# Two groups of value products in one round of the second attention, and both projections in the round between

**Profile.** How to read it: one execution, slowest core, us unless ns; L and a number is a source line. 1 busy time by engine, 2 the same in 40 slices (tenths; PEclk the granted TensorE clock), 3 DMA queues, 4 the chain that set the end, 5 groups by cost and what they waited for, 6 DMA issues and landing times.

```text
span 120.8 us, 2459 instructions; the slowest of 8 cores (118.8 to 120.8 us)
## 1 busy us (share of the span) xinstructions
PE 103.0 (85%) x885; PEld 86.7 (72%) x885; DVE 82.0 (68%) x207; ACT 78.3 (65%) x202; POOL 65.3 (54%) x88
## 2 busy tenths in 40 slices
PE   0026999968787989799999999959999999999991
PEld 0016989857565867587997988859869777696990
DVE  5629784789678767578959296999677674667002
ACT  3447999995978588737990397989587481004800
POOL 8300639937958457136997079965676464024000
DMA  3999996998600000000000000000000000000001
GB/s 98 155 309 310 328 343 110 282 342 200 256 0 0 5 0 0 5 0 3 0 0 0 5 0 3 0 5 0 0 3 5 0 0 0 0 0 5 0 0 65
DMA packets 3020, 8.57 MB, mean 71 GB/s; under 512 B 320, under 2 KB 1600, under 8 KB 3008
## 3 DMA queue, kind: packets, MB, share of 16 engines
q1 hardware_dynamic: 3008, 8.42, 23.7%
HBM read 8.22 MB, written 0.20 MB: 70 GB/s over the span
## 4 chain that ended last, share of the span: by engine, by line
PE 57%; ACT 19%; DVE 9%; DMA 5%; POOL 3%; issue 3%; SPq 1%; DVEq 0%; ACTq 0%
PE bank L364 10%; ACT rel_part L646 8%; PE bank L396 6%; PE bank L275 6%; DMA wqkv<-in_wqkv 5%; PE bank L965 5%; PE bank L523 5%; PE bank L950 5%; PE bank L761 4%; PE bank L936 4%; PE bank L943 3%; PE bank L283 3%; ACT Q1W L991 2%; ACT QK_part L819 2%; PE bank L778 2%
## 5 line engine op out<-in xcount | busy, mean ns | idle before, releaser
L508 POOL TENSOR_TENSOR probs<-probs,rsum 112x448 f32<-112x448 f32 (+2 forms) x30 | 25.0, 846 | 13.5 <-DVE rsum L971 7.9
L467 ACT ACTIVATE probs<-bank,nmax 112x224 f32<-112x224 f32 (+1 forms) x48 | 21.6, 469 | 4.3 <-DVE nmax L454 4.3
L454 DVE TENSOR_REDUCE nmax<-bank 112x2 f32<-112x448 f32 (+2 forms) x30 | 17.5, 599 | 2.7 <-PE bank L943 2.5
L653 DVE TENSOR_TENSOR rel<-bank,rel_part 64x384 fp32r<-64x384 f32 x16 | 8.9, 556 | 4.0 <-ACT rel_part L646 3.6
L290 ACT CAST xnH<-bank 128x256 fp32r<-128x256 f32 x6 | 2.2, 374 | 13.3 <-PE bank L283 13.2
L646 ACT ACTIVATE rel_part<-bank,pack 64x384 fp32r<-64x384 f32 x16 | 10.0, 626 | 0.9 <-PE bank L621 0.6
L467 ACT ACTIVATION_READ_ACCUMULATOR probs<-bank,nmax 112x1 f32 (+1 forms) x48 | 10.2, 213 | 0.0
L488 ACT COPY PT<-bank 112x448 f32<-112x448 f32 (+1 forms) x10 | 5.6, 557 | 7.1 <-PE bank L950 4.3
L231 POOL TENSOR_TENSOR lnrs<-lnag,mhalf 128x1 f32<-128x1 f32 x6 | 3.5, 590 | 11.7 <-DVE lnag L226 11.6
L283 PE MATMUL bank<-pack,xhat 128*128 128x128 f32 x16 | 4.5, 357 | 5.8 <-DVE xhat L313 5.8
L488 DVE COPY PT<-bank 128x512 f32<-128x512 f32 (+1 forms) x14 | 9.0, 651 | 0.3 <-PE bank L761 0.2
(11 more groups left out here) (172 smaller groups left out, 325.2 us busy)
## 6 DMA issues: line engine op xcount, KB each, us to landing
fc<-in_fc SPq DMA_DIRECT2D x2, 768.0 KB, 14.5
fc<-in_fc SPq DMA_DIRECT2D x2, 576.0 KB, 19.5
wk<-in_wk SPq DMA_DIRECT2D x1, 768.0 KB, 11.3
wq<-in_wq SPq DMA_DIRECT2D x1, 768.0 KB, 12.9
hot_whole<-in_hot SPq DMA_DIRECT2D x1, 672.0 KB, 7.2
wqkv<-in_wqkv SPq DMA_DIRECT2D x3, 192.0 KB, 6.1
wv<-in_wv SPq DMA_DIRECT2D x1, 576.0 KB, 14.2
wo<-in_wo SPq DMA_DIRECT2D x1, 576.0 KB, 20.1
```

Of the source, the lines that this page charges most:

```text
L454: nc.vector.tensor_reduce(nmax[0:view.shape[0], u % RING, 0:view.shape[1]], view, AX.X, ALU.max, negate=True)\
L467: nc.scalar.activation(probs[u % PROBS][0:rows, t, 0:cols], view[:, t, :], ACT.Exp, bias=nmax[0:rows, u % RING, t:t + 1], accum_out=esum[0 ...
L508: nc.gpsimd.tensor_tensor(view, view, scale.broadcast_to(list(view.shape)), ALU.mult).then_inc(self.scaled, 1)
L653: nc.vector.tensor_tensor(dst, src, part, ALU.subtract).then_inc(self.rel_mix, 1)
```

**Timings so far.**

| what | before |
|---|---|
| time, median of 3 runs | 121.43 us (121.35 to 121.92) |
| the profiled execution's own time | 122.61 us |
| span in the profile, slowest core | 120.8 us (all cores 118.8 to 120.8) |
| granted TensorE clock, all cores | 0.998 to 1.0 of full speed |
| TensorE matmul (PE) busy | 103.0 us (85%) |
| VectorE (DVE) / ScalarE (ACT) / GpSimd (POOL) busy | 82.0 / 78.3 / 65.3 us |
| the chain that ended last, TensorE's share | 57% of the span |
| rounds of the second attention | 84.70 to 106.84 us of the span |

**Task.**

```python
xn = _layernorm(x)                                # per position, C = 192
q, k, v = xn @ wq + bq, xn @ wk + bk, xn @ wv + bv # each (256, 12 * 48)
logits = einsum('thd,Thd->htT', q, k) / sqrt(48)
logits += bias_h[..., :, None] + bias_w[..., None, :]   # q times relative positions
attn = softmax(logits, axis=-1)                   # 12 x 256 x 256
out = einsum('htT,Thd->thd', attn, v).reshape(256, 576) @ wo + bo
x2 = x + out
return x2 + gelu(_layernorm(x2) @ w1 + b1) @ w2 + b2
```

**Patch.** In the second attention the value products move from one group a round, one round after the group's transposes, to groups 0 and 1 in round 2, groups 2 and 3 in round 4, group 4 in round 5 and group 5 behind the last round. Groups 0 and 1 are projected in round 3, groups 2 and 3 in round 5, groups 4 and 5 at the end. A pair of groups shares the bank O_BANK, one in each half, and one VectorE instruction adds the bias to both. PT1 has eight buffers where it had four. The first attention takes the new form of the tables with the order that it had.

```diff
--- before.py
+++ after.py
@@ -56,6 +56,7 @@
 D1 = 48
 PAIRS = HEADS // 2
 LPB = 4
+PROBS1 = 8
 RELS = H // LPB
 
 
@@ -172,7 +173,7 @@
         rel1 = sb("rel1", [P, PAIRS, T], F32R)
         rel1_part = sb("rel1_part", [P, PAIRS, T], F32R)
         V1 = sb("V1", [P, NT, HEADS, HALF])
-        PT1 = sb("PT1", [P, 4, 2, T])
+        PT1 = sb("PT1", [P, PROBS1, 2, T])
         AO1 = sb("AO1", [P, PAIRS, T])
         hT = sb("hT", [P, NM, T])
 
@@ -493,12 +494,13 @@
                     if self.pt_before(u + 1, engine):
                         pe.wait_ge(self.pt[engine], self.pt_before(u + 1, engine))
 
-            def pe_values(self, pe, g):
-                if g == 0:
+            def pe_values(self, pe, groups):
+                if groups[0] == 0:
                     pe.wait_ge(self.v_out, self.v_products)
-                if g and self.values_bank(g) is self.values_bank(g - 1):
-                    pe.wait_ge(self.ao, g)
-                self.values(pe, g).then_inc(self.pv, 1)
+                elif self.values_bank(groups[0]) is O_BANK:
+                    pe.wait_ge(self.ao, groups[0])
+                for g in groups:
+                    self.values(pe, g).then_inc(self.pv, 1)
 
             def pool_run(self, pool):
 
@@ -510,10 +512,16 @@
             def values_bank(self, g):
                 return O_BANK
 
-            def dve_values(self, dve, g):
-                dve.wait_ge(self.pv, g + 1)
-
-                nc.vector.tensor_scalar(self.attended[:, g, :], self.values_bank(g)[:, 0:T], pcol(f"vb{self.l}", g), None, ALU.add).then_inc(self.ao, 1)
+            def dve_values(self, dve, groups):
+                g, n = groups[0], len(groups)
+                dve.wait_ge(self.pv, g + n)
+                if n == 1:
+                    nc.vector.tensor_scalar(self.attended[:, g, :], self.values_bank(g)[:, 0:T], pcol(f"vb{self.l}", g), None, ALU.add)\
+                      .then_inc(self.ao, 1)
+                    return
+                bias = PACK[f"vb{self.l}"].start + g
+                nc.vector.tensor_tensor(self.attended[:, g:g + n, :], O_BANK[:].rearrange("p (n q) -> p n q", n=n),
+                                        pack[:, bias:bias + n].unsqueeze(2).broadcast_to([P, n, T]), ALU.add).then_inc(self.ao, n)
 
             def pe_project(self, pe, g):
 
@@ -528,10 +536,6 @@
             def dve_add(self, dve, t):
                 dve.wait_ge(self.y, 1)
                 nc.vector.tensor_tensor(x[:, t, :], Y_BANK[:, t * C:(t + 1) * C], x[:, t, :], ALU.add).then_inc(self.done, 1)
-
-            def ended(self, p):
-
-                return [self.ends[u] for u in (2 * p, 2 * p + 1) if u in self.ends]
 
             def pe_run(self, pe):
                 n = len(self.units) // 2
@@ -543,15 +547,13 @@
                         self.pe_scores(pe, p + RING // 2)
                     self.pe_transpose(pe, 2 * p)
                     self.pe_transpose(pe, 2 * p + 1)
-                    for g in self.ended(p - self.project_after):
+                    for g in self.project_in.get(p, ()):
                         self.pe_project(pe, g)
-                    for g in self.ended(p - 1):
-                        self.pe_values(pe, g)
-                for g in self.ended(n - 1):
-                    self.pe_values(pe, g)
-                for p in range(n - self.project_after, n):
-                    for g in self.ended(p):
-                        self.pe_project(pe, g)
+                    if p in self.values_in:
+                        self.pe_values(pe, self.values_in[p])
+                self.pe_values(pe, self.values_in[n])
+                for g in self.project_in[n]:
+                    self.pe_project(pe, g)
 
             def act_run(self, act):
                 n, ahead = len(self.units), self.ahead
@@ -586,10 +588,9 @@
                             self.copy_probs(dve, u, nc.vector.tensor_copy)
                         if more and u % 2 == 0:
                             self.dve_reciprocals(dve, 2 * p + RING)
-                    for g in self.ended(p - 1):
-                        self.dve_values(dve, g)
-                for g in self.ended(n - 1):
-                    self.dve_values(dve, g)
+                    if p in self.values_in:
+                        self.dve_values(dve, self.values_in[p])
+                self.dve_values(dve, self.values_in[n])
 
 
             FRONT = (("k", 0), ("k", 1), ("k", 2), ("r", 0), ("r", 1), ("r", 2), ("r", 3), ("k", 3), ("k", 4), ("k", 5))
@@ -684,11 +685,11 @@
                 for g in range(NG0):
                     units += [("main", GH0 * g + j) for j in range(GH0)] + [("rem", 2 * g + j) for j in range(2)]
                 super().__init__(0, units, done[0])
-                self.ends = {self.group_units(g)[-1]: g for g in range(NG0)}
                 self.attended, self.out_weight, self.v_products = AO0, wproj0, 3
+                self.values_in, self.project_in = {3: (0,), 6: (1,), 9: (2,)}, {4: (0,), 7: (1,), 9: (2,)}
                 self.v_before = (0, 1)
 
-                self.ahead, self.project_after = 3, 2
+                self.ahead = 3
                 self.q_part, self.q_done, self.k_part, self.k_out = (sem("a0_" + k) for k in
                                                                      ("q_part", "q_done", "k_part", "k_out"))
                 self.xgath, self.gath = sem("a0_xgather"), sem("a0_gather")
@@ -893,10 +894,10 @@
             def __init__(self):
                 self.norm = Norm(2, lambda t: (done[1], t + 1))
                 super().__init__(1, list(range(HEADS)), done[2])
-                self.ends = {self.group_units(g)[-1]: g for g in range(PAIRS)}
                 self.attended, self.out_weight, self.v_products = AO1, wo1, 4
+                self.values_in, self.project_in = {2: (0, 1), 4: (2, 3), 5: (4,), 6: (5,)}, {3: (0, 1), 5: (2, 3), 6: (4, 5)}
                 self.v_before = (1, 2)
-                self.ahead, self.project_after = 3, 2
+                self.ahead = 3
                 self.q_out, self.q_done, self.q_low = (sem(n) for n in ("a1_q_out", "a1_q_done", "a1_q_low"))
                 self.k_high, self.k_out = sem("a1_k_high"), sem("a1_k_out")
                 self.window, self.tables, self.table_done, self.rel_order = H, rel1_table, table1_done, "l n g"
@@ -920,7 +921,7 @@
                 return range(2 * g, 2 * g + 2)
 
             def values_before(self, u):
-                return u // 2 - 1
+                return (u - PROBS1) // 2 + 1
 
             def scores(self, pe, g):
                 dst = self.score_view(2 * g), self.score_view(2 * g + 1)
@@ -952,7 +953,7 @@
                 return mm
 
             def pt_views(self, u):
-                return PT1[:, u % 4, :, :].rearrange("p k q -> p (k q)"), self.pt_bank(u)[:, 0:2 * T]
+                return PT1[:, u % PROBS1, :, :].rearrange("p k q -> p (k q)"), self.pt_bank(u)[:, 0:2 * T]
 
             def values_bank(self, g):
 
@@ -960,10 +961,11 @@
 
             def values(self, pe, g):
                 self.pe_copied(pe, self.group_units(g)[-1])
+                at = T * int(g in (1, 3))
                 for kc in range(2):
                     for j in range(2):
-                        mm = nc.tensor.matmul(self.values_bank(g)[HALF * j:HALF * (j + 1), 0:T], V1[:, kc, 2 * g + j, :],
-                                              PT1[:, (2 * g + j) % 4, kc, :], start=(kc == 0), stop=(kc == 1))
+                        mm = nc.tensor.matmul(self.values_bank(g)[HALF * j:HALF * (j + 1), at:at + T], V1[:, kc, 2 * g + j, :],
+                                              PT1[:, (2 * g + j) % PROBS1, kc, :], start=(kc == 0), stop=(kc == 1))
                 return mm
 
             def dve_reciprocals(self, dve, u):
```

**Estimate beforehand.** The prediction took TensorE to bound the kernel where the change acts. Two new value pairings save 0.28 us and new waits cost nothing, so 121.43 - 0.28 = 121.15 us, range 120.75 to 121.65.

**After the run.** Run time stayed within half a per cent, down by 0.46%.

| what | before | after |
|---|---|---|
| time, median of 12 runs each, measured in turn | 121.88 us (121.35 to 122.6) | 121.31 us (121.05 to 121.9) |
| ratio to before | | 0.9954, 95% interval 0.9933 to 0.9976 |
| the profiled execution's own time | 122.61 us | 121.41 us |
| span in the profile, slowest core (all cores) | 120.8 us (118.8 to 120.8) | 119.6 us (118.6 to 119.6) |
| matmul busy | 103.0 us | 103.0 us |

The time fell by 0.46%, 0.57 us, with an interval of 0.29 to 0.82 us. The last line of the table is the stretch from the end of the value weights' products (the x20 piece of the chain) to the end of the last projection (the start of the next x12 piece). It repeats within 0.03 us from core to core, so it tells differences that the time, which spreads over more than 1 us, cannot.

The account below looks back on a forecast made before the run.

Parts of the forecast that it names:

- TensorE sets the time, and its products only change order: Where the change acts, the chain is TensorE's pieces alone, 84.70 to 106.84 us; no product fewer, only instructions reordered.
- Pairing values saves 0.14 us a pair, 0.28 us in all: Second attention: a value group takes 1.01 us alone, two in a row 1.88; two new pairings save 0.28 us.
- Only the way into the values was counted: Second attention: the saving, 0.28 us, was taken from value pieces alone, 1.01 us single against 1.88 us paired.
- The 1.51 us of the last two projections read as partly a wait for the last bias add: End of the rounds: one projection takes 0.65 us, the last two 1.51, including the wait for the last bias add.
- Counting nothing for pairing projections: Projections on TensorE: 0.65 us alone, 1.51 for two at the end with a wait included, so no saving was counted.
- The paired bias add just fits between values and projections: Before projections 2 and 3: the 0.7 us add fits beside two transposes of about 1 us; no wait expected.
- VectorE, which the prediction held to be worth nothing: Beside TensorE: two saved VectorE instructions, 0.48 us each against one of 0.7 us, are off the path.
- The scores move up without waiting for the exponentials: After round 1: scores start at 89.83 instead of 90.85 us, with unit 5's exponentials some 0.7 us ahead; no wait.
- the exponential that the prediction named: Unit 5's last exponential, needed by the next scores: began at 88.61 us, took 0.49, some 0.7 us ahead.
- The outcome on the other side: Early scores or transposes wait for ScalarE and GpSimd, paired add late: about 1 us, 122.1 us; slower by over 0.5%: 0.09.

**Why the prediction was right, and which of its steps were off.**

**The main cause.** TensorE works through the rounds of the second attention with next to no waiting for another engine, and its value products are the only ones there on a 128*64 tile, between products on other tiles. Entering them costs about 0.15 us and leaving them 0.15 us for transposes and 0.20 us for projections. The change makes three visits to that tile out of five, and so saves two ways in and one way out to transposes, some 0.46 us; the other way out that it saves, to scores, cost nothing more than they pay anyway. That, less 0.11 us of a new wait, is the 0.35 us by which the rounds became shorter (22.13 to 21.78 us on the median core), inside the 0.29 to 0.82 us by which the time fell.

It is shown from several sides. With all value products on the full tile, in the old order, a single group took 0.86 us and a pair 1.73, so nothing was left that pairing could save, and the rounds took 21.29 us in spite of two new waits; that kernel has four value instructions a group in place of eight and leaves out the second head of each, so it alone would not tell the tile from the number of instructions. With the values cut in two around each projection, all on the tiles they had, the rounds took 23.50 us and the kernel 1.05% more, while a projection put between two halves of the transposes, all three on the full tile, cost nothing in the round where its bias add was early: 2.54 us split, 2.53 unsplit (two later projections of that kernel ran into their adds, and its rounds took 22.84 us). With eight buffers for the transposed probabilities in place of four, and nothing else changed, the rounds took 22.12 us, and the time did not change.

How far the rounds explain the time, over all kernels (change of the rounds against 22.13 us, as a share of the median of before in the same comparison, beside the measured ratio less one):

| kernel | rounds, us | share | measured |
|---|---|---|---|
| the change | 21.78 | -0.29% | -0.46% |
| eight buffers alone | 22.12 | 0.0% | +0.06% |
| first pair a round later | 22.24 | +0.09% | +0.08% |
| values split by projections | 23.50 | +1.13% | +1.05% |
| transposes split by projections | 22.84 | +0.58% | +0.60% |
| the change with two narrow adds | 21.67 | -0.38% | -0.40% |
| values on the full tile | 21.29 | -0.69% | -0.78% |

**TensorE sets the time, and its products only change order: right.** Matmul busy time is 103.0 us before and after, and no piece of another engine entered the chain in the rounds.

**Pairing values saves 0.14 us a pair, 0.28 us in all: right, a little low.** A single group takes 1.02 us by the starts of its neighbours, a pair 1.88, so two pairs saved 0.32 us.

**Only the way into the values was counted: the missing term.** The prediction took the saving from the length of the value pieces alone. The transposes of round 4 stood behind values before and took 1.02 us; behind the projections they take 0.87. That is 0.15 us more, and it could have been read from the old chain, where the transposes behind values took 1.02 to 1.03 us and those behind scores 0.87. The kernel with the value products of the first pair of groups, and their projections, a round later puts these transposes behind values again, and they took 1.02 us again.

**The 1.51 us of the last two projections read as partly a wait for the last bias add: wrong for the kernel before, but by little.** A single projection put behind half a group of values, its add long done, took 0.85 us where behind transposes it takes 0.65. The 0.20 us is the way out of the 128*64 tile, and it explains all but 0.01 us of 1.51 against 1.30. The last add of the kernel before stood close behind it:

```profile
105.38 0.49 DVE L516 TENSOR_SCALAR AO<-bank,pack 128x256 f32<-128x256 f32 x1 [0.38 <-PE bank L965]
```

It ended at 105.87, and the second of the two projections went on from there without a visible break: by the trace its four instructions and the three ahead of them start 0.16 to 0.17 us apart. In the full-tile kernel, where the way out is gone, the same wait came forward: the two projections took 1.49 us, 0.19 of it for the last add, which ended 0.13 us ahead of the second. So the turn and the add both stand at about 1.5 us here: to take away the turn alone gained 0.02 us on this piece, and the wait for the add alone is worth 0.01 us by the starts above.

Counting nothing for pairing projections was right: two in a row behind transposes take 1.30 us, twice 0.65.

**The paired bias add just fits between values and projections: wrong by 0.11 us.** Its length was well taken (0.69 us measured, 0.7 estimated), and it ended 0.22 us ahead of the projections of groups 2 and 3: the add ran from 99.97 for 0.69 us, the projections from 100.88. But they took 1.41 us instead of 1.30. With two narrow adds, the first of which ended 0.50 us ahead, they took 1.30, and the rounds 21.67 us. Here VectorE, which the prediction held to be worth nothing, did set a term. So saving a VectorE instruction cost the kernel 0.11 us of the gain. How long ahead an add must end is told below.

**The scores move up without waiting for the exponentials: right.** The fifth pair of scores began at 89.02 us, straight behind the transposes, and took the usual 0.91 + 0.67 us; the exponential that the prediction named had begun at 87.80 for 0.48 us and ended 0.74 us ahead. One step further it fails: with the first values moved out of round 2 as well, the next transposes waited 0.20 us.

The outcome on the other side, about 1 us slower because early scores wait once the first value products no longer fill round 1, and because the paired add comes late, had only its second half come true, with 0.11 us. The errors of +0.04 and +0.15 us and of -0.11 us almost cancel, which is why a forecast of -0.28 us and a measured -0.35 us in the rounds lie close; that closeness is in part luck. So is the closeness of the times, 121.15 us forecast and 121.31 measured: the forecast started from 121.43 us for the kernel before, which measured 121.88 in the comparison. The measured drop of 0.57 us is twice the forecast 0.28, and what it holds beyond the 0.35 us of the rounds lies within its interval and is not explained here.

The Trainium skill's page TensorEngine Tiling (Array Packing), section Key Properties, states: "Changing tiling mode (not just tile) drains the TensorE". By that rule the pauses of 0.17 and 0.39 us in the weight loads around the 128*64 products, in which nothing is waited for, are what one expects, and the runs agree with it: turns between kinds on the 128*128 tile took no time (2.54 us with a projection between the transposes, 2.53 without), turns into and out of the 128*64 tile took 0.15 to 0.20 us.

**What to carry to other kernels.**

Where TensorE is the chain, read the same group of products in the trace behind different neighbours: a piece that is 0.15 us longer behind one kind than behind another prices the turn, and both sides of a turn have to be counted. Put products on the same tile shape together, and let those between them be of one shape; their kind didn't matter here. And when instructions on another engine are merged to go with it, look at when the first consumer could have started: here two adds of half the width were better than one, by 0.11 us in the rounds. Where two causes hold the same piece, as the turn and the last add did here, a run that removes one of them shows little, and the other has to be looked for.

**What the runs showed of the hardware that was not expected.**

- A change of the tile's shape has a price on both sides, about 0.15 us into 128*64 products, 0.15 us out to transposes and 0.20 us out to projections. The scores, on a 64*128 tile, took 0.91 us behind full-tile transposes and behind 128*64 values alike, so a visit to the 128*64 tile between the two adds nothing on that way out. That doesn't make the way free. The twelve instructions of a score group run in pairs, and in the kernel before, behind transposes, the pairs began at 87.09, 87.31, 87.43, 87.55, 87.67 and 87.79: the first took 0.22 us, the others 0.12. So about 0.1 us is lost at the start of the scores too, whichever tile stands ahead. As they never stand behind products on their own tile here, no run shows that it is the turn.
- A projection, which loads a VectorE result as its weights, reaches full pace only about 0.33 us behind the end of the add. The cases agree, each the time by which the add ended ahead of the projection plus what the piece took beyond its usual length: 0.22 + 0.11 us for the wide add, 0.09 + 0.24 and 0.13 + 0.19 us in the kernel with full-tile values. The two projections that ran into their adds in the kernel with the transposes split fit as well, with 0.05 + 0.27 and 0.06 + 0.27 us. An add that ends ahead of its projection can still be late.
- The eight cores enter the rounds up to 2.0 us apart, and then take the same 22.12 to 22.14 us. For a change of 0.3% the stretch of the trace is the measurement, and the time its check.
